# Two of four layer normalisations move from VectorE to ScalarE in a fused graph-network kernel

**Profiler page.** The page is one execution under the profiler, slowest core; times in us unless marked ns, Lnnn a source line. Parts: engine busy times, 40 slices in busy tenths (PEclk is TensorE's granted clock), DMA queues, the critical chain, the costliest instruction groups (busy, mean ns, idle before and its releaser), DMA issues.

```text
span 114.4 us, 2581 instructions; the slowest of 8 cores (112.8 to 114.4 us)
## 1 busy us (share of the span) xinstructions
PE 102.8 (90%) x976; PEld 78.3 (68%) x976; DVE 92.2 (81%) x263; ACT 76.0 (66%) x176; POOL 34.5 (30%) x43
## 2 busy tenths in 40 slices
PE   6999999999799999999999999995889999999700
PEld 6867577655375544697566989993768969988600
DVE  5549896999999799989975994698897999666440
ACT  4126996847466597195899897798659688475200
POOL 2050398999950500002250022202010220240120
PEclk9999999999999999999999999999999999999995
DMA  2979962000000000000000000000000000001111
GB/s 61 233 135 406 361 116 97 0 6 0 0 0 9 3 0 6 0 0 0 6 0 0 6 0 0 0 0 0 3 0 6 0 3 21 25 0 52 49 28 32
DMA packets 2976, 4.75 MB, mean 42 GB/s; under 512 B 272, under 2 KB 1680, under 8 KB 2960
## 3 DMA queue, kind: packets, MB, share of 16 engines
q1 hardware_dynamic: 2960, 4.54, 14.2%
HBM read 4.02 MB, written 0.52 MB: 40 GB/s over the span
## 4 chain that ended last, share of the span: by engine, by line
PE 54%; DVE 15%; ACT 11%; DMA 7%; issue 6%; POOL 2%; SPq 1%; POOLq 1%; DVEq 0%; ACTq 0%
PE bank L578 11%; PE bank L524 8%; PE bank L591 7%; DMA adj_in<-in_adj_t 7%; PE bank L500 6%; DVE neg_max L817 4%; PE bank L560 3%; DVE probs_one L845 3%; ACT q_eo L365 3%; PE bank L472 3%; PE bank L548 3%; ACT q_eo L271 2%; PE bank L428 2%; PE bank L633 2%; POOL inv_std L254 2%
## 5 line engine op out<-in xcount | busy, mean ns | idle before, releaser
L254 POOL TENSOR_TENSOR inv_std<-var_eps,mhalf 128x2 f32<-128x2 f32 x16 | 12.9, 805 | 63.8 <-DVE var_eps L895 63.8
L319 ACT ACTIVATE probs<-bank 128x512 f32<-128x512 f32 x32 | 16.8, 601 | 7.4 <-PE bank L500 6.2
L817 DVE TENSOR_REDUCE neg_max<-bank 128x2 f32<-128x512 f32 x32 | 20.0, 682 | 1.7 <-PE bank L472 1.7
L845 DVE SCALAR_TENSOR_TENSOR probs_one<-codes,probs 128x1024 f32<-128x1024 int8 x16 | 19.3, 1225 | 0.2 <-issue 0.2
L346 ACT ACTIVATE hid<-bank,first 128x256 f32<-128x256 f32 x32 | 13.2, 470 | 6.2 <-PE bank L578 6.1
L578 PE MATMUL bank<-ff_in,w_late 128*128 128x256 f32 x64 | 16.6, 389 | 0.1
L591 PE MATMUL bank<-w_late,hid 128*128 128x128 f32 x128 | 16.2, 276 | 0.0
L591 PEld LDWEIGHTS bank<-w_late,hid 128*128 128x128 f32 x128 | 15.2, 192 | 0.1
L578 PEld LDWEIGHTS bank<-ff_in,w_late 128*128 128x128 f32 x64 | 11.1, 190 | 2.5 <-issue 0.4
L901 DVE TENSOR_SCALAR norm<-bank,moments,inv_std 128x128 f32<-128x128 f32 x24 | 8.7, 404 | 3.4 <-POOL inv_std L254 3.2
L524 PE MATMUL bank<-probs,v_two 128*32 128x256 f32 x128 | 10.2, 389 | 0.3 <-DVE probs_one L845 0.2
(11 more groups left out here) (99 smaller groups left out, 183.7 us busy)
## 6 DMA issues: line engine op xcount, KB each, us to landing
adj_in<-in_adj_t SPq DMA_DIRECT2D x4, 256.0 KB, 7.8
w_late<-in_w_late SPq DMA_DIRECT2D x2, 512.0 KB, 9.2
w_late<-in_w_late SPq DMA_DIRECT2D x1, 578.0 KB, 9.0
out<-norm SPq DMA_DIRECT2D x4, 128.0 KB, 2.5
x_rest<-in_x_rest SPq DMA_DIRECT2D x1, 384.0 KB, 4.7
first<-in_first SPq DMA_DIRECT2D x1, 271.0 KB, 3.2
wv<-in_w_v SPq DMA_DIRECT2D x2, 128.0 KB, 7.5
bvb<-in_bv SPq DMA_DIRECT2D x1, 256.0 KB, 10.3
```

What stands on the lines that cost most here:

```text
L254: nc.gpsimd.tensor_tensor(inv_std[b][:], var_eps[b][:], mhalf[:], ALU.pow).then_inc(inv_done[n], 1)
L319: nc.scalar.activation(probs[:, 4 * c + p, :], bank[T_BANK[b][c][p]][:, :], ACT.Exp).then_inc(exp_done, 1)
L817: nc.vector.tensor_reduce(neg_max[:, b, c, :].rearrange("p (g j s) -> p g j s", j=2, s=DH)[:, p, :, 0], bank[S_BANK[b][c][p]][:, :].rearra ...
L845: nc.vector.scalar_tensor_tensor(out=by_head(probs_one[:, both, :]), in0=here, scalar=1.0, in1=src, op0=ALU.is_equal, op1=ALU.mult).then_i ...
```

**Starting point.**

- device time, median of 3 runs: 116.39 us (116.35 to 116.93)
- the profiled execution's own time: 116.29 us
- its span on the slowest core (core 2 of 8; the cores are 112.8 to 114.4): 114.4 us
- TensorE matmul busy: 102.8 us (90%)
- VectorE busy: 92.2 us (81%)
- ScalarE busy: 76.0 us (66%)
- GpSimd busy: 34.5 us (30%)
- chain of work that ended last, by engine: TensorE 54%, VectorE 15%, ScalarE 11%

**Computes.**

```python
# layer 1: 8 heads of 16, 4 relations
attn = softmax(q @ k.T / sqrt(dh))
out = sum_r (attn * (adj == r)) @ v_r
x = ln(x + out @ Wo + bo, g1, beta1)                    # norm 0
x = ln(x + gelu(x @ W1 + b1) @ W2 + b2, g2, beta2)      # norm 1
# layer 2: two hops of
Wh = h @ W
e = leaky_relu(Wh @ a[:F] + (Wh @ a[F:]).T, 0.2)
h = softmax(where(adj > 0, e, -9e15), axis=1) @ Wh
# then
h = ln(x + h, g_ln1, b_ln1)                             # norm 2
out = ln(h + relu(h @ w_ff1 + b_ff1) @ w_ff2 + b_ff2, g_ln2, b_ln2)  # norm 3
def ln(x, g, b):
    return (x - mean(x)) * rsqrt(var(x) + 1e-5) * g + b
```

**Patch.** Norms 0 and 1 are normalised by ScalarE, as an activation with a scale (the inverse deviation) and a bias for each partition; the bias, minus the mean times the inverse deviation, is worked out by GpSimd in two small operations. GpSimd adds epsilon for all four norms, and VectorE's `add_eps` is gone. Norm 2 and norm 3 keep their normalisation on VectorE. The order of the calls is new on all engines, and so is the placing of the results in the 8 PSUM banks; at the start, TensorE makes the queries and keys of graphs 2 and 3 later and the values earlier. ScalarE's program has five table loads in place of seven. No matrix product is added or removed. The diff, without most of the bank tables and without TensorE's order:

```diff
-Q_BANK = (0, 4, 2, 3)
+Q_BANK = (0, 4, 0, 5)
...
-SUM_BANK = ((4, 7, 3, 2), (5, 5, 1, 5), (6, 1, 4, 7), (4, 2, 4, 4))
...
+SUM_BANK = ((6, 1, 6, 3), (5, 0, 1, 2), (3, 6, 1, 6), (0, 5, 1, 1))
...
-        var_eps, inv_std = each("var_eps", [128, NC]), each("inv_std", [128, NC])
+        var_eps, inv_std, shift = each("var_eps", [128, NC]), each("inv_std", [128, NC]), each("shift", [128, NC])
...
+        shift_ready = sems("shift_ready", 3)
...
                 def invert_std(b, n):
 
+                    pool.wait_ge(averaged[n], b + 1)
+                    nc.gpsimd.tensor_scalar(var_eps[b][:], moments[b][:, :, 1], EPS, None, ALU.add).then_inc(var_ready[n], 1)
+                    if n < 2:
+                        nc.gpsimd.tensor_scalar(shift[b][:], moments[b][:, :, 0], -1.0, None, ALU.mult)
                     pool.wait_ge(var_ready[n], b + 1)
                     nc.gpsimd.tensor_tensor(inv_std[b][:], var_eps[b][:], mhalf[:], ALU.pow).then_inc(inv_done[n], 1)
-
-                add_ones_rows(0); value_weights(); spread_value_biases(); code(0); hide(0); code(1); code(2); code(3)
-                add_ones_rows(1); add_ones_rows(2); add_ones_rows(3); hide(1); hide(2); hide(3); invert_std(0, 0)
-                invert_std(1, 0); invert_std(0, 1); invert_std(2, 0); invert_std(1, 1); invert_std(3, 0)
-                invert_std(2, 1); invert_std(3, 1); invert_std(0, 2); invert_std(1, 2); invert_std(0, 3)
-                invert_std(2, 2); invert_std(3, 2); invert_std(1, 3); invert_std(2, 3); invert_std(3, 3)
+                    if n < 2:
+                        pool.wait_ge(inv_done[n], b + 1)
+                        nc.gpsimd.tensor_tensor(shift[b][:], shift[b][:], inv_std[b][:], ALU.mult).then_inc(shift_ready[n], 1)
+
+                add_ones_rows(0); value_weights(); code(0); code(1); code(2); code(3); hide(0); hide(1)
+                spread_value_biases(); hide(2); hide(3); add_ones_rows(1); add_ones_rows(2); add_ones_rows(3)
+                invert_std(0, 0); invert_std(0, 1); invert_std(1, 0); invert_std(2, 0); invert_std(3, 0)
+                invert_std(1, 1); invert_std(2, 1); invert_std(3, 1); invert_std(0, 2); invert_std(1, 2)
+                invert_std(0, 3); invert_std(2, 2); invert_std(3, 2); invert_std(1, 3); invert_std(2, 3)
+                invert_std(3, 3)
...
+                def normal(b, n):
+
+                    act.wait_ge(shift_ready[n], b + 1)
+                    for c in range(NC):
+                        last = nc.scalar.activation(norm[b][:, c, :], bank[SUM_BANK[n][b]][:, D * c:D * c + D], ACT.Identity,
+                                                    bias=shift[b][:, c:c + 1], scale=inv_std[b][:, c:c + 1])
+                    last.then_inc(normed[n], 1)
...
-                exp_table(); keep_first_q(); count_odd(0); keep_qk(1); keep_qk(2); keep_qk(3); count_odd(1)
-                count_odd(2); count_odd(3); copy_values(0); copy_values(1); copy_values(2); exps(0, 0, 0); exps(0, 0, 1)
-                exps(0, 0, 2); exps(0, 0, 3); copy_values(3); exps(0, 1, 0); exps(0, 1, 1); exps(0, 1, 2); exps(0, 1, 3)
-                keep_prepared(); exps(1, 0, 0); exps(1, 0, 1); exps(1, 0, 2); exps(1, 0, 3); invert_denominators(0)
-                exps(1, 1, 0); exps(1, 1, 1); exps(1, 1, 2); exps(1, 1, 3); exps(2, 0, 0); exps(2, 0, 1); exps(2, 0, 2)
-                exps(2, 0, 3); exps(2, 1, 0); exps(2, 1, 1); exps(2, 1, 2); exps(2, 1, 3); invert_denominators(1)
-                keep_turned(0, 0); keep_residual(0, 0); gelu_table(); hidden_act(0, 0, 0); hidden_act(0, 0, 1)
-                exp_table(); invert_denominators(2); exps(3, 0, 0); exps(3, 0, 1); exps(3, 0, 2); exps(3, 0, 3)
-                exps(3, 1, 0); keep_turned(1, 0); exps(3, 1, 1); keep_residual(1, 0); exps(3, 1, 2); exps(3, 1, 3)
-                keep_turned(0, 1); gelu_table(); hidden_act(1, 0, 0); keep_turned(2, 0); keep_column(0, 0)
-                keep_residual(2, 0); hidden_act(1, 0, 1); slant(0, 0); exp_table(); invert_denominators(3)
-                hop_exps(0, 0); gelu_table(); hidden_act(2, 0, 0); hidden_act(2, 0, 1); second_input(0)
-                keep_turned(1, 1); keep_turned(3, 0); keep_column(1, 0); keep_residual(3, 0); keep_column(0, 1)
-                slant(1, 0); hidden_act(3, 0, 0); slant(0, 1); hidden_act(3, 0, 1); keep_turned(2, 1); exp_table()
-                hop_exps(1, 0); keep_column(2, 0); hop_exps(0, 1); slant(2, 0); second_input(1); keep_turned(3, 1)
-                hop_exps(2, 0); keep_column(1, 1); keep_column(3, 0); slant(1, 1); slant(3, 0); second_input(2)
-                keep_turned(0, 2); keep_residual(0, 1); keep_column(2, 1); hop_exps(1, 1); hop_exps(3, 0)
-                hidden_act(0, 1, 0); hidden_act(0, 1, 1); slant(2, 1); second_input(3); hop_exps(2, 1)
-                keep_column(3, 1); keep_turned(1, 2); slant(3, 1); keep_residual(1, 1); hidden_act(1, 1, 0)
-                hop_exps(3, 1); hidden_act(1, 1, 1); keep_turned(2, 2); keep_residual(2, 1); hidden_act(2, 1, 0)
-                hidden_act(2, 1, 1); keep_turned(3, 2); keep_residual(3, 1); hidden_act(3, 1, 0); hidden_act(3, 1, 1)
+                exp_table(); keep_first_q(); count_odd(0); keep_qk(1); count_odd(1); count_odd(2); count_odd(3)
+                copy_values(0); copy_values(1); copy_values(2); keep_prepared(); keep_qk(2); exps(0, 0, 0)
+                exps(0, 0, 1); exps(0, 0, 2); exps(0, 0, 3); copy_values(3); exps(0, 1, 0); exps(0, 1, 1); exps(0, 1, 2)
+                exps(0, 1, 3); exps(1, 0, 0); exps(1, 0, 1); exps(1, 0, 2); exps(1, 0, 3); keep_qk(3)
+                invert_denominators(0); exps(1, 1, 0); exps(1, 1, 1); exps(1, 1, 2); exps(1, 1, 3); exps(2, 0, 0)
+                exps(2, 0, 1); exps(2, 0, 2); exps(2, 0, 3); exps(2, 1, 0); exps(2, 1, 1); exps(2, 1, 2); exps(2, 1, 3)
+                normal(0, 0); invert_denominators(1); keep_turned(0, 0); keep_residual(0, 0); gelu_table()
+                hidden_act(0, 0, 0); hidden_act(0, 0, 1); exp_table(); invert_denominators(2); exps(3, 0, 0)
+                exps(3, 0, 1); normal(0, 1); exps(3, 0, 2); exps(3, 0, 3); exps(3, 1, 0); exps(3, 1, 1); exps(3, 1, 2)
+                exps(3, 1, 3); keep_turned(0, 1); normal(1, 0); normal(2, 0); keep_turned(1, 0); keep_column(0, 0)
+                keep_residual(1, 0); slant(0, 0); keep_turned(2, 0); invert_denominators(3); keep_residual(2, 0)
+                hop_exps(0, 0); gelu_table(); hidden_act(1, 0, 0); hidden_act(1, 0, 1); hidden_act(2, 0, 0)
+                hidden_act(2, 0, 1); normal(3, 0); second_input(0); keep_turned(3, 0); keep_residual(3, 0); normal(1, 1)
+                hidden_act(3, 0, 0); keep_column(0, 1); keep_turned(1, 1); normal(2, 1); slant(0, 1); keep_column(1, 0)
+                hidden_act(3, 0, 1); slant(1, 0); keep_turned(2, 1); exp_table(); hop_exps(0, 1); keep_column(2, 0)
+                hop_exps(1, 0); slant(2, 0); normal(3, 1); second_input(1); keep_turned(3, 1); keep_column(1, 1)
+                hop_exps(2, 0); keep_column(3, 0); slant(1, 1); keep_turned(0, 2); slant(3, 0); keep_residual(0, 1)
+                second_input(2); hop_exps(1, 1); keep_column(2, 1); hidden_act(0, 1, 0); hop_exps(3, 0); slant(2, 1)
+                hidden_act(0, 1, 1); second_input(3); hop_exps(2, 1); keep_column(3, 1); keep_turned(1, 2); slant(3, 1)
+                keep_residual(1, 1); hidden_act(1, 1, 0); hop_exps(3, 1); hidden_act(1, 1, 1); keep_turned(2, 2)
+                keep_residual(2, 1); hidden_act(2, 1, 0); hidden_act(2, 1, 1); keep_turned(3, 2); keep_residual(3, 1)
+                hidden_act(3, 1, 0); hidden_act(3, 1, 1)
...
-                def add_eps(b, n):
-
-                    dve.wait_ge(averaged[n], b + 1)
-                    nc.vector.tensor_scalar(var_eps[b][:], moments[b][:, :, 1], EPS, None, ALU.add).then_inc(var_ready[n], 1)
...
-                    add_max(1); add_folded_biases(); mask(0, 0, 0); mask(0, 0, 1); row_max(2, 0, 0); mask(0, 1, 0)
+                    add_max(1); add_folded_biases(); mask(0, 0, 0); mask(0, 0, 1); mask(0, 1, 0); row_max(2, 0, 0)
                     mask(0, 1, 1); row_max(2, 0, 1); row_max(2, 0, 2); row_max(2, 0, 3); more_values(more)
-                    mask_rest(0, 0, 0, more); mask_rest(0, 0, 1, more); mask(1, 0, 0); mask_rest(0, 1, 0, more)
-                    mask_rest(0, 1, 1, more); spread_denominators(0); row_max(2, 1, 0); row_max(2, 1, 1)
-                    row_max(2, 1, 2); row_max(2, 1, 3); normalize(0); mask_rest(1, 0, 0, more); add_max(2)
-                    mask(1, 0, 1); statistics(0, 0); mask(1, 1, 0); average(0, 0); mask(1, 1, 1); add_eps(0, 0)
-                    mask(2, 0, 0); normal(0, 0); mask_rest(1, 0, 1, more); mask_rest(1, 1, 0, more)
-                    mask_rest(1, 1, 1, more); spread_denominators(1); mask(2, 0, 1); mask(2, 1, 0); mask(2, 1, 1)
-                    mask_rest(2, 0, 0, more); row_max(3, 0, 0); normalize(1); row_max(3, 0, 1); row_max(3, 0, 2)
```

(163 more changed lines are left out.)

20 lines of the change are left out of this document (4 added, 16 removed).

**Outcome.** Change in run time: +1.8%.

The kernel after took 118.52 us (median of 4 runs, 118.19 to 119.03), the kernel before 116.37 us in the runs beside it. The ratio is 1.0183, with a 95% interval of 1.0145 to 1.022: slower by 1.8%, 2.1 us. In the profiled execution (its own time 118.43 us) the spans of the cores are 114.9 to 116.6 us, against 112.8 to 114.4 before. Some executions of any of these kernels are slower, with a lower granted clock on some cores, and the ratios leave those out.

A forecast was written before the change was run, and what follows sets the result against it. TensorE was taken to bound the whole, held back in places by other engines. Gains of about 1.0, 1.3 and 0.6 us against a loss of about 0.9 us gave 2.0 us of gain: 114.4 us, range 112.6 to 116.7 us.

The forecast's parts named there:

- TensorE bounds the whole: Whole kernel: TensorE busy through most of the middle, not closely packed; other engines hold it back where the change acts.
- the 9.2 forecast from mean durations: Off VectorE: 16 normalisations of 405 ns, 6.5 us, and 16 epsilon additions of 166 ns, 2.7 us; 9.2 of 92.2 us.
- "about 0.9 us" for longer norm chains: Loss of about 0.9 us for longer norm chains through GpSimd and fuller ScalarE where a norm is waited for.
- The third new step: In a norm's GpSimd chain: two small operations more lengthen it; the third was to hide behind the power.
- A gain of 1.0 us, forecast from VectorE's full stretch around the first norm: Around the first norm: about 1.0 us gained; VectorE is busy 14.38 of 15 us from 30 to 45 us.
- A gain of 1.3 us, forecast from a ScalarE table load on the chain of waits: From 75 to 90 us: one ScalarE table load of 1.28 us lies on the chain; 1.3 us gained.
- A gain of 0.6 us, forecast from VectorE between 75 and 90 us: From 75 to 90 us: 0.6 us gained from VectorE, busy 13.10 of 15 us there.
- ScalarE's price for a normalisation: ScalarE's 16 new 128x128 activations: between 0.28 and 0.56 us each, 4.5 to 9 us in all.
- The rival named: From 60 to 90 us: fuller ScalarE and longer GpSimd chains delay TensorE's transposes, 117.6 us; slower by over 0.5% had 0.16.

**Why the prediction was wrong.**

The prediction was 114.4 us, 2.0 us faster; the kernel became 2.1 us slower. The main cause is the path of norms 0 and 1 over GpSimd, on which ScalarE and TensorE wait.

- **Where the kernel was held back.** That TensorE bounds the whole and that VectorE and ScalarE hold it back in places was right. What followed from it, that a freed VectorE frees TensorE, was not: VectorE's busy time fell from 92.2 to 85.6 us, from 60 to 75 us even from 10.84 to 5.80, and TensorE wasn't served earlier. (The 6.6 us freed are also fewer than the 9.2 forecast from mean durations. The instructions overlap: in the kernel before, 24 normalisations of 405 ns made 8.7 us.) With the GpSimd chain of norms 0 and 1 left out of both kernels, all the rest of the change (VectorE's relief, two table loads less, new orders, homes and start) came to a ratio of 0.9936 against 0.9946: nothing that can be measured.
- **The step that failed most: "about 0.9 us" for longer norm chains.** That was the price set for the new GpSimd steps between a norm's averages and its normalisation, together with a fuller ScalarE. It was worked out from an undisturbed GpSimd step of 195 ns, 0.3 to 0.6 us a norm. Where no VectorE mask (the 1.2 us step that masks the attention weights by relation) was near, that held: steps took 0.19 to 0.23 us and the path 1.59 us for 1.01. The third new step didn't hide behind the power, as had been forecast: all four GpSimd steps ran one after another. And a step that began beside a mask lasted until the mask had ended: additions of 0.22 us took 1.1 to 1.3 us, products of 0.20 us 0.64 and 0.72. Graph 1's norm 0 took 3.19 us from its averages to the normalisation, against 1.26 before, and graph 2's, queued behind it, 3.60 against 2.90. Leaving the chain out gave back 2.5% (2.9 us) in the kernel after and 0.5% (0.6 us) in the kernel before. The difference of 2.2 us is as large as the measured loss: **the main cause is the norms' path over GpSimd, longer at most norms, stretched beside VectorE's masks, behind which ScalarE and TensorE wait in order.** The warning was in the trace of before: two of its powers took 1.62 and 1.59 us, the usual one 0.69.
- **A gain of 1.0 us, forecast from VectorE's full stretch around the first norm.** It became a loss of 0.7 us there, by the time at which TensorE had done a given sum of work, and a gain of 0.4 us once the chain was left out. In the new order the first norm's averages stood behind more masks and ended at 38.15 us, for 36.63 before. The path behind them was as long as before, 2.96 for 2.93 us, but TensorE, which hadn't waited at this transpose, now waited 1.16 us.
- **A gain of 1.3 us, forecast from a ScalarE table load on the chain of waits.** Two loads went, five are left, and one still lies on that chain: at 78.99 us, 1.28 us, right before the exponentials of a hop. A load that goes elsewhere doesn't shorten the place where one is waited for.
- **A gain of 0.6 us, forecast from VectorE between 75 and 90 us.** VectorE's busy time fell from 13.10 to 11.88 us there and TensorE's from 13.05 to 12.90. Without the chain it was 13.08: no gain either way.
- **ScalarE's price for a normalisation, 0.28 to 0.56 us.** Right: 460 ns, 6.5 us busy for 16. What wasn't priced is that ScalarE stood idle 3.8 us in front of them.
- **The rival named** (a fuller ScalarE and longer chains through GpSimd make TensorE wait for transposes) is what happened in its second half, 118.5 us for its 117.6. Its first half isn't: without the GpSimd chain ScalarE has the same normalisations and the kernel took 115.15 us. The rival should have had the larger chance.

The other suspect was the start, where on one core, the slowest, the row maxima paused 1.0 us because ScalarE waited for the adjacency transfer ahead of the next keys. With that wait moved behind them the ratio was 1.0178 in place of 1.0183. The new orders by themselves aren't at fault, since without the chain they run as fast as the old ones. What they add to the price of the chain isn't shown. The move in the old orders took 123.8 us (4.7 us more than before on a core that lost no clock), and the norms put back on VectorE in the new orders 122.4 us, each with places of the calls chosen for that run alone.

What stays open: how the 2.9 us divide between the stretch and the number of steps. By the time at which TensorE had done a given sum of work, an estimate, about 2.8 of 3.1 us were lost by the end of the three norms with stretched steps, and 0.4 at the later ones without. With two GpSimd steps instead of four the kernel took 117.5 us; at the first norm the chain kept its 2.96 us, and much of the gain of 1.0 us came where two graphs' chains stand in line. A run in which no mask stands beside a norm wasn't tried.

**What to carry to other kernels.**

Price work that moves to another engine by the whole path until its user, not by busy time: an engine with two thirds of its time free can still deliver a norm 2 us later. Before putting short GpSimd steps on a path that is waited for, look for GpSimd instructions of the same form beside VectorE's busy stretches: the minimum and the maximum of one group (0.69 and 1.62 us for the power here) say more than its mean. And relieving a busy engine pays only where the trace shows the bounding engine waiting for it.

**What the runs showed of the hardware.**

- A GpSimd addition or product on 128x2 values takes 0.19 to 0.23 us and a power 0.69 to 0.73 us, but one that begins while a VectorE mask (two inputs in SBUF, 1.2 us) is under way outlasts the mask: additions and products ended 0.05 to 0.09 us behind its end and took up to 1.3 us, and powers ended 0.55 to 0.59 us behind it and took 1.6 us or a little more. The Trainium skill, page "SBUF — State Buffer", section "Who interferes with whom", says that a VectorE instruction with two SBUF inputs contends with a GpSimd instruction that reads SBUF, and that the port pair they share is an exclusive lock. The trace agrees in this order. In the other order no wait shows: with a power under way for 0.10 to 0.49 us when a mask began, the mask took its usual 1.2 us and the power 0.69 to 0.73. ScalarE's normalisations, 0.80 or 0.81 us for two everywhere above, show no such stretch.
- The step behind takes over the stretch: with the addition back on VectorE the next GpSimd step took 1.14 us, and with two steps left the power took 1.61 us and the product behind it, beside the next mask, 1.15 us.
- A ScalarE activation of 128x128 from PSUM takes 460 ns and one of 128x256 562 ns, so half the elements save a fifth of the time. A table load takes 1.28 us; the Trainium skill, page "ScalarE: Activation LUTs", section "What ACT_TABLE_LOAD costs", has about 1283 ns for it, and this trace agrees. The 1380 ns of drain that the section adds don't show: in the kernel after, core 0, a load ran from 78.99 to 80.27 us, and the next exponential began at 80.29.
